# A decoder block with routed experts: work reordered in a step, indirect transfers set apart, three buffers of rows

**Profile.** The page is one execution under the profiler, slowest core; times in us unless marked ns, Lnnn a source line. Parts: engine busy times, 40 slices in busy tenths (PEclk is TensorE's granted clock), DMA queues, the critical chain, the costliest instruction groups (busy, mean ns, idle before and its releaser), DMA issues.

```text
span 933.8 us, 36954 instructions
## 1 busy us (share of the span) xinstructions
PE 772.6 (83%) x14483; PEld 619.8 (66%) x14483; DVE 655.7 (70%) x1784; ACT 590.0 (63%) x1185; POOL 600.9 (64%) x761
## 2 busy tenths in 40 slices
PE   4779897887887787888788777699889999999990
PEld 3456666665665665666566555488768989998870
DVE  2246778787776868767957767677957777778873
ACT  3567888677676777777677655445226666666650
POOL 5376657876866967966966857433815666666662
PEclk9899999898898998888989988799999999999995
DMA  9311012202201122122022120400122333336766
GB/s 242 69 48 48 17 36 56 62 26 57 60 29 50 35 57 54 31 57 54 26 62 57 35 61 17 147 22 24 47 52 86 88 89 90 88 92 176 213 197 174
DMA packets 95751, 68.48 MB, mean 73 GB/s; under 512 B 9392, under 2 KB 87739, under 8 KB 95584
## 3 DMA queue, kind: packets, MB, share of 16 engines
q1 hardware_dynamic: 84304, 47.88, 19.6%
q0 software_dynamic: 8640, 16.93, 5.2%
q10 hardware_dynamic: 2640, 1.31, 0.5%
HBM read 42.99 MB, written 24.02 MB: 72 GB/s over the span
## 4 chain that ended last, share of the span: by engine, by line
PE 42%; POOL 22%; DVE 13%; issue 12%; ACT 8%; DMA 2%; SPq 1%; POOLq 0%; ACTq 0%; DVEq 0%
POOL routed L1163 8%; PE pair_x L820 7%; PE bank L838 7%; POOL Qblk L1120 4%; PE pair_y L820 3%; POOL phi L1148 3%; PE pair_x L652 3%; PE bank L740 2%; POOL Kblk L1120 2%; PE pair_x L728 2%; PE pair_y L728 2%; PE bank L508 2%; PE bank L806 2%; ACT Am L923 2%; PE bank L828 2%
## 5 line engine op out<-in xcount | busy, mean ns | idle before, releaser
L1241 POOL DMA_INDIRECT mixed<-f_y,f_x x142 | 138.8, 978 | 96.1 <-issue 64.1
L1163 POOL DMA_INDIRECT routed<-c_row,c_idx x128 | 133.6, 1044 | 41.0 <-issue 41.0
L652 PE MATMUL pair_x<-con,Ex 128*128 128x128 f32 x512 | 79.4, 305 | 38.0 <-ACT Am L923 33.6
L1120 POOL TENSOR_TENSOR Qblk<-qT,con 128x512 f32<-128x512 f32 x64 | 66.8, 1050 | 54.1 <-DVE qT L1290 53.8
L838 PEld LDWEIGHTS bank<-Qblk,Am 128*128 128x128 f32 x568 | 82.4, 190 | 19.3 <-issue 9.3
L652 PEld LDWEIGHTS pair_x<-con,Ex 128*128 128x128 f32 x512 | 64.6, 157 | 44.4 <-issue 39.5
L838 PE MATMUL bank<-Qblk,Am 128*128 x568 | 88.2, 278 | 1.4 <-DVE Am L1594 1.0
L952 ACT ACTIVATE Ex<-Ex 128x1024 f32<-128x1024 f32 x64 | 67.3, 1051 | 21.7 <-DVE Ex L1334 21.7
L1330 DVE TENSOR_REDUCE mx<-pair_y 128x16 f32<-128x1024 f32 x64 | 77.3, 1207 | 4.2 <-PE pair_y L563 3.7
L563 PE MATMUL pair_y<-Kblk,KQ 32*64 32x256 f32 x1024 | 79.9, 432 | 0.0
L1334 DVE TENSOR_TENSOR Ex<-pair_y,mx 128x1024 f32<-128x1024 f32 x64 | 78.4, 1224 | 2.2
(11 more groups left out here) (210 smaller groups left out, 2237.0 us busy)
## 6 DMA issues: line engine op xcount, KB each, us to landing
f_x<-routed SPq DMA_DIRECT2D x142, 65.0 KB, 1.8
ctxD<-in_ctx SPq DMA_DIRECT2D x32, 256.0 KB, 4.3
ctxP<-in_ctx SPq DMA_DIRECT2D x16, 256.0 KB, 2.9
maskB<-in_mask_BxS_if SPq DMA_DIRECT2D x16, 256.0 KB, 4.7
Cblk<-mixed SPq DMA_DIRECT2D x16, 256.0 KB, 3.2
Kblk<-mixed SPq DMA_DIRECT2D x16, 256.0 KB, 3.6
block_out<-X SPq DMA_DIRECT2D x11, 256.0 KB
mixed<-f_y,f_x POOLq DMA_INDIRECT x142, 2.3
```

The source lines that it names most:

```text
L652: ins = pe.transpose(banks[s][:, rp * P:(rp + 1) * P], Ex[:, j % 2, rp // 2, s, rp % 2 * 2:rp % 2 * 2 + 2, :] .rearrange("p r n -> p (r n) ...
L1120: return pool.tensor_tensor(dst[:, j, :, :, :], both.to_broadcast([P, 2, RH, T]), rows, ALU.mult)
L1163: pool.indirect_dma_start(routed[:, :], bass.IndirectOffsetOnAxis(ap=c_idx[:, par, t, n:n + 1], axis=0), c_row[:, par, t, n, :], None, bou ...
L1241: pool.indirect_dma_start(mixed[:, :], bass.IndirectOffsetOnAxis(ap=f_x[:, u, D + 1:D + 2].bitcast(I32), axis=0), f_y[:, u, :], None, boun ...
```

**Timings so far.**

| what | value |
| --- | --- |
| median of 3 runs | 933.66 us (932.5 to 934.46) |
| the profiled execution | 935.56 us, span 933.8 us |
| busy in the span: PE, DVE, POOL, ACT | 83%, 70%, 64%, 63% |
| POOL's transfers to the lists (L1163) | x128, 133.6 us busy, mean 1044 ns, 41.0 us idle just before them |
| PE's transposes of probabilities (L652) | x512, 79.4 us busy, eight to a pair, 64 pairs |
| DVE's two steps of the shift (L1330, L1334) | x64 each, mean 1207 and 1224 ns |
| shares of the chain that ended last | PE 42%, POOL 22%, DVE 13%, issue 12%, ACT 8% |
| POOL's tick (L1090) that opens a group's transfers | at 335.35 and 369.87 us |
| last shared-expert product on the chain | ends at about 691 us |

**Reference program.**

```python
def _L0_ffn_ref(x, ln_scale, ln_bias, gate_w, Wg, Wu, Wd, sWg, sWu, sWd):
    ...
    xn = (xf - mu) * jax.lax.rsqrt(var + LN_EPS) * ln_scale + ln_bias
    logits = xn @ gate_w.T
    probs = jax.nn.softmax(logits, axis=-1)
    tk_probs, tk_idx = jax.lax.top_k(probs, TOP_K)
    ...
    out = _swiglu(xf, sWg, sWu, sWd)
    for e in range(NUM_EXPERTS):
        out = out + w[:, e:e + 1] * _swiglu(xf, Wg[e], Wu[e], Wd[e])
    return out.reshape(B, S, H)
...
x = x + _L0_attn_ref(_layernorm(x, axis=-1), L0_attn_Wq, L0_attn_Wk, L0_attn_Wv, L0_attn_Wo)
x = x + _L0_xattn_ref(_layernorm(x, axis=-1), ctx_1024, ctx_1024, mask_BxS2_if1)
x = x + _L0_ffn_ref(_layernorm(x, axis=-1), L0_ffn_ln_scale, ...)
```

**Change tried.** Three things are changed. Within a step, work changes its place: PE does the values of linear attention one pair later, ahead of the transposes of the probabilities; DVE does its shift in the even slots instead of the odd ones, and the two divisions of linear attention one slot later; ScalarE normalises for the first attention behind the exponential of the features. On POOL each indirect transfer stands behind another operation instead of behind a transfer; in the last step the transfers of the last group stand among the splits of the experts' weights. The rows c_row and indices c_idx have three buffers instead of two.

```diff
+C_RING = 3
...
-        c_row = sb("c_row", [P, 2, GT, TOP, ROW])
+        c_row = sb("c_row", [P, C_RING, GT, TOP, ROW])
...
+                    last_a, last_aj = pair_before(a, j)
+                    if on(last_a):
+                        a_values(last_a, last_aj, par if j else odd)
                     if on(last_b):
                         b_probs_T(last_b, last_j, a, j)
...
-                    if on(a):
-                        a_values(a, j, par)
...
-                if since(c, 2):
-
-                    act.wait_ge(c_sc[par], 16 * TOP * GT // 2 * (c - par))
-                normalise(c, x_tile(c), c_rs, c_nm, lambda t: c_row[:, par, t, 0, 0:D], S["c_rsd"], S["c_xf"])
+                if since(c, C_RING):
+
+                    act.wait_ge(c_sc[c % C_RING], 16 * TOP * GT * (c // C_RING))
...
+                    if k == 5 and on(e):
+                        a_norm(e)
...
-                    if k == 4 and on(e):
-                        a_norm(e)
...
-            def c_scatter(d, par, t):
-
-                if t == 0:
+                pool.tensor_tensor(dst[:, :, half, :], src[:, :, 1 - half, :],
+                                   turn[:, half * HALF:(half + 1) * HALF].rearrange("p (o f) -> p o f", o=1)
+                                   .to_broadcast([P, GT * 2 * H, HALF]),
+                                   ALU.mult).then_inc(S["a_r2"], 1)
+
+            def c_scatter(d, par, t, n):
+
+                if t == 0 and n == 0:
                     pool.wait_ge(S["c_idxd"], d + 1)
                     pool.wait_ge(S["c_cp"], d + 1)
                     pool.wait_ge(S["c_ch"], C_STEPS * d + C_STEPS)
                     if since(d, 1):
                         pool.wait_ge(S["c_tick"], d)
                     carry_wait(1).then_inc(S["c_tick"], 1)
-                for n in range(TOP):
-                    pool.indirect_dma_start(routed[:, :], bass.IndirectOffsetOnAxis(ap=c_idx[:, par, t, n:n + 1], axis=0),
-                                            c_row[:, par, t, n, :], None, bounds_check=ROWS - 1, oob_is_err=False)\
-                        .then_inc(c_sc[par], 16)
+                pool.indirect_dma_start(routed[:, :], bass.IndirectOffsetOnAxis(ap=c_idx[:, d % C_RING, t, n:n + 1], axis=0),
+                                        c_row[:, d % C_RING, t, n, :], None, bounds_check=ROWS - 1, oob_is_err=False)\
+                    .then_inc(c_sc[d % C_RING], 16)
...
+                between = on(d - 1) and not s_is_last(s - 1)
+                scattered = on(d) and not s_is_last(s)
                 for k in range(GS):
-                    if k in (0, 2) and on(a):
-                        a_block(a, 2 + k // 2, par)
+                    if k == 0 and on(a):
+                        a_block(a, 2, par)
+                    if k == 0 and between:
+                        c_scatter(d - 1, odd, 1, 1)
                     if k == 0 and on(b):
                         b_block(b, 3, par)
-                    if k == 2 and on(f):
-                        a_rope(f)
+                    if k == 0 and between:
+                        c_scatter(d - 1, odd, 2, 0)
+                    if k == 0 and on(a):
+                        a_block(a, 3, par)
+                    if k == 0 and between:
+                        c_scatter(d - 1, odd, 2, 1)
+                    for half in range(2):
+                        if k == 2 and on(f):
+                            a_rope(f, half)
+                        if k == 2 and between:
+                            c_scatter(d - 1, odd, 3, half)
                     if k == 2 and on(c):
                         rsqrt(c, c_mv, c_rs, c_nm, S["c_ag"], S["c_pw"], S["c_rsd"], S["c_xf"])
                     if k == 4 and on(c):
                         c_variance(c)
-                    if k in (3, 5, 7) and on(h):
+                    if k in (3, 5) and on(h):
                         b_block(h, k // 2 - 1, odd)
                     if k == 3 and on(h):
                         b_bias(h, odd)
                         rsqrt(e, a_mv, a_rs, a_nm, S["a_ag"], S["a_pw"], S["a_rsd"], S["a_xnd"])
                     if k == 5 and on(h):
                         rsqrt(h, b_mv, b_rs, b_nm, S["b_ag"], S["b_pw"], S["b_rsd"], S["b_xnd"])
-                    if k in (6, 7) and on(f):
-                        a_block(f, k - 6, odd)
-                    if k < 2 and on(d - 1) and not s_is_last(s - 1):
-                        c_scatter(d - 1, odd, k + 2)
-                    if s_is_last(s):
-                        for t in range(GT if k == 1 else 0):
-                            c_scatter(d, par, t)
-                    elif k >= 6 and on(d):
-                        c_scatter(d, par, k - 6)
+                    for n in range(2):
+                        if k == 6 and on(f):
+                            a_block(f, n, odd)
+                        if k == 6 and scattered:
+                            c_scatter(d, par, 0, n)
+                    if k == 7 and on(h):
+                        b_block(h, 2, odd)
+                    if k == 7 and scattered:
+                        c_scatter(d, par, 1, 0)
                     if isinstance(s, int) and s == GROUPS and k == GS - 1:
                         split_shared_weights()
                     if s_is_last(s):
-                        for n in range(max(3 * (k - 2), 0), min(3 * (k - 1), E)):
-                            split_weights(n)
+                        if k in (2, 3):
+                            split_weights(2 * k - 4)
+                            split_weights(2 * k - 3)
+                        if k >= 4:
+                            c_scatter(d, par, k - 4, 0)
+                            split_weights(k)
+                            c_scatter(d, par, k - 4, 1)
...
-                    if k % 2 and on(b):
+                    if k % 2 == 0 and on(b):
                         b_shift(b, j)
                     if k == 0 and on(h):
+                        b_context(h, odd)
+                    if k == 1 and on(h):
                         a_divide(h, 1)
-                        b_context(h, odd)
                     if k == (0 if s_is_last(s) else 1) and on(d):
                         c_first(d)
...
-                    if k == 4 and on(a):
+                    if k == 5 and on(a):
```

More of the change, by code:

```diff
@@ L236, in decoder_block @@
         c_at = sb("c_at", [P, GT, TOP])
-        c_idx = sb("c_idx", [P, 2, GT, TOP], I32)
+        c_idx = sb("c_idx", [P, C_RING, GT, TOP], I32)
         c_place = sb("c_place", [P, GT, TOP])
@@ L283, in decoder_block @@
             c_st c_ag c_pw c_rsd c_xf c_cp c_v1 c_v2 c_ve2 c_rsd2 c_xfT_ps c_xfTd c_lg_ps c_ch c_ex c_seld
-            c_ps c_posd c_hitd c_atd c_read c_idxd c_tick c_sc0 c_sc1
+            c_ps c_posd c_hitd c_atd c_read c_idxd c_tick c_sc0 c_sc1 c_sc2
             t_ch t_done t_spare t_padded
@@ L289, in decoder_block @@
         S = {n: stack.enter_context(nc.semaphore(n)) for n in names}
-        c_sc = [S["c_sc0"], S["c_sc1"]]
+        c_sc = [S["c_sc0"], S["c_sc1"], S["c_sc2"]]
         f_in = [stack.enter_context(nc.semaphore(f"f_in{u}")) for u in range(UNROLL)]
@@ L426, in _ @@
             sp.wait_ge(S["t_spare"], 16 * len(PARTS))
-            for m in range(2):
-                sp.wait_ge(c_sc[m], 16 * GT * TOP * (GROUPS // 2))
+            for m in range(C_RING):
+                sp.wait_ge(c_sc[m], 16 * GT * TOP * len(range(m, GROUPS, C_RING)))
             for n in range(UNROLL):
@@ L680, in c_norm_T @@
                 for t in range(GT):
-                    ins = pe.transpose(banks[FRONT1][:, t * P:(t + 1) * P], c_row[:, par, t, 0, 0:D], ident)
+                    ins = pe.transpose(banks[FRONT1][:, t * P:(t + 1) * P], c_row[:, c % C_RING, t, 0, 0:D], ident)
                 ins.then_inc(S["c_xfT_ps"], 1)
@@ L961, in c_norm @@
             def c_norm(c, par):
-                if since(c, 2):
-                    act.wait_ge(c_sc[par], 16 * TOP * GT // 2 * (c - par))
-                normalise(c, x_tile(c), c_rs, c_nm, lambda t: c_row[:, par, t, 0, 0:D], S["c_rsd"], S["c_xf"])
+                if since(c, C_RING):
+                    act.wait_ge(c_sc[c % C_RING], 16 * TOP * GT * (c // C_RING))
+                normalise(c, x_tile(c), c_rs, c_nm, lambda t: c_row[:, c % C_RING, t, 0, 0:D], S["c_rsd"], S["c_xf"])
             def c_norm_evac(c, par):
@@ L974, in c_second_row @@
                 act.wait_ge(S["c_xf"], GT * c + GT)
-                act.copy(c_row[:, par, :, 1, 0:D], c_row[:, par, :, 0, 0:D]).then_inc(S["c_cp"], 1)
+                act.copy(c_row[:, c % C_RING, :, 1, 0:D], c_row[:, c % C_RING, :, 0, 0:D]).then_inc(S["c_cp"], 1)
             def c_exp(c):
@@ L1138, in b_bias, with a_rope @@
                     .then_inc(S["b_bi"], 1)
[L1140 to L1144, removed]
+            def a_rope(f, half):
+                if half == 0:
+                    pool.wait_ge(S["a_qkd"], 2 * f + 2)
+                    if since(f, 1):
+                        pool.wait_ge(S["a_kT_ps"], f)
```

(10 more changed lines are left out.)

**Outcome.** The kernel now needs 3.4% more time.

| kernel | median | runs | ratio to before, 95% interval |
| --- | --- | --- | --- |
| before | 932.84 us | 926.85 to 936.34 | |
| after | 964.45 us | 959.77 to 967.77 | 1.0343 [1.0312, 1.0374] |

The change makes the kernel 3.4% slower, about 32 us. The profiled execution of after has a span of 963.7 us against 933.8 us.

A forecast was written before the change was run, and what follows sets the result against it. No engine is full; a loop through all engines sets the step's period. Terms -0.4 - 0.5 - 1.1 - 0.7 + 2.4 = -0.3 us a step, about 5 us over sixteen, plus some 3 us of side path: 926 us, 903 to 944.

The forecast's parts named there:

- The shift: On DVE, the last pair's shift now stands ahead of the feature step and the weights: up to 2.4 us enter the loop.
- Fill: The pipeline's first steps: no term of their own; the sum took sixteen steps at -0.3 us, about 5 us.
- The 0.4 us for the gaps: On POOL, five transfers per step no longer follow another transfer, each 0.08 us cheaper: 0.4 us a step saved.
- the 0.5 us for long transfers: On POOL, if the long indirect transfers vanish, eight transfers save 0.06 us each: 0.5 us more a step.
- some 3 us of a side path: On ScalarE, moving the first normalisation removes a side path: some 3 us where that path ended last.
- The values were to leave the loop: On PE, values (1.06 us) moved ahead of the transposes leave the loop and fill the wait for Am; 1.1 us in the sum.
- The 0.7 us for faster transposes: On PE, transposes that took 1.94 us would come down to their mean set of 1.24 us: up to 0.7 us a step.
- The other side, as forecast,: Strongest way to slower: slow transposes, long transfers remain, shift paid in full; +0.9 us in sixteen steps, 948 us; slower 0.30.

**Why the prediction was wrong.**

The forecast was 926 us and a small gain; the kernel took 964.5 us, 3.4% more than before. The main cause is DVE's shift, moved from the odd to the even slots: with that one move taken back and everything else of the change kept, the kernel took 926.6 us, a ratio of 0.9948 to before instead of 1.0343. So the move costs 0.0395 x 932 = 37 us, more than the whole loss, and the other parts together give about 5 us back.

The step that failed is what was set off against the shift. The forecast weighed its 2.4 us a step against 0.9 us to be saved by POOL and 1.8 us by PE, both in full, which made -0.3 us a step; and it counted nothing for the steps in which the pipeline fills. Ten full steps, split at the marks of the loop through all engines, show what came of each term (means in us):

| stretch of the loop | before | after | after, shift alone back | transfers apart alone |
| --- | --- | --- | --- | --- |
| POOL's tick, which opens a group's transfers, to the end of its factors c_nm | 20.00 | 20.20 | 20.16 | 19.64 |
| c_nm to the start of ScalarE's exponential, through ScalarE's normalisation and PE | 10.28 | 9.06 | 8.92 | 9.95 |
| the exponential | 1.06 | 1.06 | 1.06 | 1.06 |
| its end to DVE's feature step | 0.03 | 2.40 | 0.03 | 0.03 |
| feature step to the next tick, through the weights | 4.41 | 4.41 | 4.42 | 4.42 |
| whole step | 35.77 | 37.12 | 34.58 | 35.10 |

Against before, the shift brought +2.37 us a step (forecast +2.4), PE and ScalarE -1.22 (forecast -1.8), and POOL +0.20 (forecast -0.9): +1.35 us a step instead of -0.3. (The 34.5 us that the forecast gave for a step was one of the shorter ones; its sum does not use it.)

**The shift (forecast: up to 2.4 us a step, for the last pair).** Right in mechanism and in size. The last pair's shift stands ahead of the feature step, waits there for PE's scores, and holds back work whose input from ScalarE is ready: in one step of after the exponential ended at 458.69 us, and the features started at 461.08. This came in 13 of 16 steps, 13 x 2.37 = 31 us of the 41 us by which the span of after (963.7 us) exceeds that with the shift back (923.1 us). DVE's idle time ahead of the shift, 4.2 us in before, is 88.9 us in after. The shift of the second pair now stands ahead of the statistics that POOL's factors need, but that costs little: c_nm ends 20.20 us behind the tick, and 20.16 us with the shift back. How the other 10 us divide among the first three shifts was not measured. With the last shift alone put back behind the weights the kernel took 952.9 us, since then three shifts stand ahead of those statistics; that run does not price the last shift.

**Fill (forecast: nothing).** The sum counted sixteen full steps. Between the first and the sixth exponential, before any transfer was issued, 13.3 of the 29.9 us between the two spans were lost: these five steps took 124.5 us before and 137.8 us after. With the shift back they took 129.3 us, so 8.5 us of this is the shift's as well.

**POOL (forecast: 0.4 and 0.5 us a step).** Its own time came down: with the transfers set apart alone, with the three buffers and the last group's new place, the idle time ahead of the transfers fell from 41.0 to 32.7 us and their busy time from 133.6 to 131.4 us, together 0.66 us a step, and the kernel took 923.4 us, 8.3 us less than before. The 0.4 us for the gaps was sized about right; the 0.5 us for long transfers was not: the mean of a transfer fell only from 1.044 to 1.027 us, though the long ones were gone from the full steps there. What was wrong is the path: of the 0.66 us only 0.36 reached c_nm there (20.00 to 19.64 us; where the rest went was not traced), and in after none, where POOL waits ten times for DVE's statistics.

**PE and ScalarE (forecast: 1.1 us and up to 0.7 us a step, and some 3 us of a side path).** Right in direction and too large. The values were to leave the loop; they stayed in it, since PE waits for the normalised rows ahead of the values and of the transposes (1.11, 0.99 and 1.90 us follow one another in the chain), and filled only PE's later wait. The 0.7 us for faster transposes did not come: in nine of after's ten steps the set before the rotated keys took 1.97 us, at a granted clock of 0.50 in the one at 414.9 us; ahead of that one and of the one at 452.1 us PE waited 3.5 and 2.9 us for the normalised rows. With the shift back the set took about 1.1 us in nine of ten steps (a granted clock of 1.00 around the one at 356.9 us). Against the transfers set apart alone, the moves of PE and ScalarE and the later divisions then save 0.5 us a full step (34.58 against 35.10) and lose 4.2 us in the fill (129.3 against 125.0 us for those five steps), so the two kernels' spans are the same (923.1 and 923.3 us). Beside DVE's new order the moves help: 979.2 us without them, 964.5 us with them. The 3 us of a side path were not measured by themselves.

**The other side, as forecast,** was 948 us: transposes that stay slow, long transfers that remain, and the shift paid in full. These conditions came about, the long transfers in part (a mean of 1.030 us), but the price, 14 us, was less than half of the loss: this sum too took POOL's gaps and the values as saved in full, and the fill at nothing.

**What to carry to other kernels.**

Moving one engine's recurring operation a slot earlier puts it ahead of everything that stood in that slot, in every repetition: list for each of them what now waits behind it and whether its own input is there by then. An operation whose input comes late belongs behind work whose input is ready, however long the queue that follows; idle time ahead of it that rises from 4 to 89 us is the sign. And a move takes work out of a chain only if it passes the wait that the chain comes through. A saving on one engine shortens a loop only where the next step waits for that engine: split the step at marks of the loop, and compare each stretch with its term of the sum. When undoing one part of a change, check what the parts that stay have come to need: the divisions had to stay late because the values had become late, and the last shift put back alone met the first ones.

**What the runs showed of the hardware.**

Small DVE operations with two inputs in SBUF can be held up by POOL's computations, and not by its indirect transfers alone. DVE's timeline of after, and POOL's in the same 5 us:

```profile
436.17 1.65 DVE L1403 TENSOR_TENSOR c_hit<-c_p,c_min 128x32 f32<-128x32 f32 x1
437.85 0.19 DVE L1404 TENSOR_TENSOR c_hit<-c_hit,con 128x32 f32<-128x32 f32 x1
438.08 0.18 DVE L1405 TENSOR_REDUCE c_m<-c_hit 128x4 f32<-128x32 f32 x1
438.30 1.77 DVE L1406 TENSOR_TENSOR c_pick<-con,c_m 128x32 f32<-128x32 f32 x1
```

```profile
435.67 1.01 POOL L1164 DMA_INDIRECT routed<-c_row,c_idx  x1 [0.17 <-issue]
436.71 1.05 POOL L1122 TENSOR_TENSOR Kblk<-ctxT,con 128x512 f32<-128x512 f32 x1
437.93 1.01 POOL L1164 DMA_INDIRECT routed<-c_row,c_idx  x1 [0.17 <-issue]
438.96 1.05 POOL L1122 TENSOR_TENSOR Qblk<-qT,con 128x512 f32<-128x512 f32 x1
```

An operation of 0.19 us, begun during a transfer, ended 0.06 us after the computation that followed the transfer on POOL (437.82 against 437.76), and so did c_pick (440.07 against 440.01); between them DVE ran at its usual length. In before, c_pick began at 345.60 during a transfer that another transfer followed, and was not held:

```profile
345.60 0.19 DVE L1387 TENSOR_TENSOR c_pick<-con,c_m 128x32 f32<-128x32 f32 x1
```

The hold begins before POOL's computation is shown to start: a 0.19 us operation begun at 436.17 would have been done by 436.71. The Trainium skill, "GPSIMD Engine Reference", Specifications, says that POOL's SBUF interfaces are shared with VectorE and contended by DVE instructions with two SBUF inputs; the trace agrees, at up to 1.6 us for each such operation. With transfers and computations in turn on POOL, that happened in most steps (c_pick's mean rose from 257 to 944 ns with the transfers set apart alone), and it cost that kernel nothing that can be seen, as DVE's routing was not what ended last there.

The other way round, long transfers are a matter of DVE's rotation and not of their neighbours on POOL. DVE and POOL in before:

```profile
237.36 1.23 DVE L1278 TENSOR_TENSOR rot<-qk,con 128x1024 f32<-128x1024 f32 x1 [0.47 <-ACT qk L890]
```

```profile
237.41 2.02 POOL L1163 DMA_INDIRECT routed<-c_row,c_idx  x1 [0.30 <-issue]
```

All six transfers of over 1.5 us in the pipeline of before, and all eight in the kernel with DVE's order new and PE's old, where each stood between two computations, began after a rotation had begun and ended 0.83 to 0.89 us behind its end. In the kernel with the transfers apart alone, where those nearest to the rotation began ahead of it, they took 1.01 us. So the 0.5 us a step for long transfers hung on when DVE rotates.
